# Edge counting in graph attention: the third one-hot of each window fetched as rows of a unit matrix by indirect DMA, and three staging buffers for the counts

**Profile.** One profiled execution on the slowest core, in us unless ns is written; L12 is line 12 of the kernel. 1 busy time (PEld: TensorE's weight loads), 2 busy tenths in 40 slices (PEclk: granted clock), 3 DMA queues, 4 the chain that ended last, 5 costly groups with the idle time before them and its releaser, 6 DMA issues.

```text
span 2191.8 us, 53903 instructions
## 1 busy us (share of the span) xinstructions
PE 1751.5 (80%) x15435; PEld 1486.3 (68%) x15435; DVE 1593.2 (73%) x3401; ACT 1231.8 (56%) x2104; POOL 1149.6 (52%) x1202
## 2 busy tenths in 40 slices
PE   5668888876777647888888888888888888888887
PEld 3446667765566436777777777777777777777764
DVE  5779999776767855777777777776777676776776
ACT  4034787888888444555555555555555554555541
POOL 5124566665555135665565556655565555655630
PEclk9999999988788879999999999999999999999999
DMA  3124677778877253334434434443344333433321
GB/s 93 23 59 90 127 140 139 148 142 144 143 137 141 63 160 106 107 109 109 107 107 109 111 106 108 109 110 103 108 110 107 110 106 104 108 109 109 106 55 30
DMA packets 141710, 236.32 MB, mean 108 GB/s; under 512 B 27965, under 2 KB 92561, under 8 KB 141626
## 3 DMA queue, kind: packets, MB, share of 16 engines
q0 software_dynamic: 49632, 142.89, 26.9%
q1 hardware_dynamic: 91994, 92.45, 18.8%
HBM read 185.52 MB, written 10.66 MB: 90 GB/s over the span
## 4 chain that ended last, share of the span: by engine, by line
PE 52%; issue 8%; another core or an unknown queue 2%; DVE 1%; ACT 1%; DMA 0%; POOL 0%; ACTq 0%; DVEq 0%; POOLq 0%
PE ps L1268 11%; PE ps L1262 10%; PE ps L1263 9%; PE ps L1246 8%; PE psA L1280 5%; PE ps L1241 4%; PE ps L1254 4%; PE ps L990 1%; PE ps L1001 0%; PE ps L998 0%; ACT h_hi L1313 0%; PE psA L1009 0%; DVE x L1062 0%; DMA ga<-table_a,idx 0%
## 5 line engine op out<-in xcount | busy, mean ns | idle before, releaser
L1217 POOL DMA_INDIRECT ga<-table_a,idx x784 | 775.3, 989 | 532.0 <-PE ps L1268 292.3
L1317 ACT ACTIVATE h<-ps 128x512 bf16<-128x512 f32 x392 | 234.0, 597 | 557.8 <-PE ps L1268 511.0
L1262 PE MATMUL ps<-wm_hi,h_hi 128*128 128x256 f32 x1568 | 434.8, 308 | 65.3 <-issue 47.9
L615 POOL DMA_INDIRECT head_n<-scr_eye,row_at x250 | 284.1, 1136 | 325.2 <-PE psC L664 227.4
L1403 DVE SCALAR_TENSOR_TENSOR rest<-ps,h 128x512 f32<-128x512 f32 x392 | 270.8, 691 | 249.6 <-ACT h L1317 221.8
L1263 PE MATMUL ps<-wm_lo,h_hi 128*128 128x256 f32 x1568 | 398.0, 285 | 21.4 <-issue 20.5
L1262 PEld LDWEIGHTS ps<-wm_hi,h_hi 128*128 128x128 f32 x1568 | 302.2, 193 | 118.0 <-issue 76.9
L1268 PE MATMUL ps<-wm_hi,h_lo 128*128 128x256 f32 x1568 | 291.4, 289 | 87.9 <-issue 85.0
L1263 PEld LDWEIGHTS ps<-wm_lo,h_hi 128*128 128x128 f32 x1568 | 303.1, 193 | 37.8 <-issue 36.6
L1268 PEld LDWEIGHTS ps<-wm_hi,h_lo 128*128 128x128 f32 x1568 | 229.1, 192 | 102.4 <-issue 100.8
L1397 DVE SCALAR_TENSOR_TENSOR h_lo<-ps,h_hi 128x512 fp32r<-128x512 f32 x392 | 265.6, 691 | 35.6 <-ACT h_hi L1313 20.3
(11 more groups left out here) (193 smaller groups left out, 2490.7 us busy)
## 6 DMA issues: line engine op xcount, KB each, us to landing
dstb<-scr_dst SPq DMA_DIRECT2D x196, 126.0 KB
cnt<-stage SPq DMA_DIRECT2D x125, 195.3 KB
cnt<-stage SPq DMA_DIRECT2D x125, 109.9 KB
ga<-table_a,idx POOLq DMA_INDIRECT x784
bw<-table_b SPq DMA_DIRECT2D x196, 63.0 KB
table_b<-cnt SPq DMA_DIRECT2D x12, 336.0 KB
head_n<-scr_eye,row_at POOLq DMA_INDIRECT x250
table_a<-pr SPq DMA_DIRECT2D x12, 224.0 KB
```

The costliest lines, as they stand in the source:

```text
L615: pool.indirect_dma_start(head_n[:, w % HEADS, s, :], None, scr_eye, bass.IndirectOffsetOnAxis(ap=row_at[:, w % ROWS_AT, s:s + 1], axis=0) ...
L1217: pool.indirect_dma_start(ga[:, u, k, :], None, table_a, bass.IndirectOffsetOnAxis(ap=idx[:, u, k:k + 1], axis=0)).then_inc(gathered[u][k] ...
L1262: pe.matmul(ps2[q][:, t % 2, :], hi, w_hi[:, k, :], start=False, stop=True, skip_group_check=True)
```

**Timings so far.**

| | us |
|---|---|
| time before, median of 3 runs (lowest to highest) | 2196.77 (2195.44 to 2197.61) |
| the profiled execution, its own time | 2193.59 |
| the profiled execution, span of the core | 2191.8 |
| TensorE / VectorE / ScalarE / GpSimd busy | 1751.5 / 1593.2 / 1231.8 / 1149.6 |

**Computes.**

```python
x = layernorm(x + attention(x, edges))                     # <- the change acts here
x = layernorm(x + edge_network(x, src, dst))

def attention(node_states, edges):                         # edges = (src, dst)
    h = node_states @ kernel
    edge_states = h[edges].reshape(E, 2 * units)
    scores = leaky_relu(edge_states @ kernel_attention, 0.2)[:, 0]
    scores_exp = exp(clip(scores, -2.0, 2.0))
    tgt = edges[:, 0]
    denom = segment_sum(scores_exp, tgt, n_nodes)
    alpha = scores_exp / (denom[tgt] + EPS)
    return segment_sum(h[edges[:, 1]] * alpha[:, None], tgt, n_nodes)
```

**Change tried.** The third right one-hot of a window's head is no longer made by ScalarE. GpSimd issues a third indirect DMA per window for it, from `scr_eye` into one of three `third_n` buffers, after the copy of the next window's row numbers and after a wait for the window three back to be summed. The row numbers are now copied from the float keys `edge_keys` (three per window, from float to integer) instead of the integer table `n_idx`, which goes. The `stage` buffers for evicted counts grow from two to three, and the waits on their stores with them.

```diff
@@ -31,7 +31,8 @@
 RING = 4
 KEYS = TILES + 6
 HEADS = 3
-ROWS_AT = HEADS + 1
+STAGES = 3
+ROWS_AT = HEADS + 2
 PACK = 1024
 
 
@@ -254,7 +255,7 @@
             step(dve.memset(T.edge_keys[:, :, TILES:KEYS], -1.0))
             step(dve.memset(T.row_keys[:, 1, KEYS - 1:KEYS], -1))
             step(dve.memset(T.win_tab[:, NWIN:NWIN + WPB], 0))
-            step(dve.memset(T.n_idx[:, TILES:KEYS], 0))
+            step(dve.memset(T.edge_keys[:, 1, TILES:KEYS], 0.0))
 
             dve.wait_ge(dst_edges_in, 48)
             step(dve.tensor_copy(keys[:, 3, :], e_dst[:, :]))
@@ -304,7 +305,6 @@
             dve.wait_ge(keys_read, ACT_TILES)
             step(dve.tensor_copy(T.row_keys[:, 0, :], T.edge_keys[:, 0, :]))
             step(dve.tensor_copy(T.row_keys[:, 1, 0:KEYS - 1], T.edge_keys[:, 0, 1:KEYS]))
-            step(dve.tensor_copy(T.n_idx[:, 0:TILES], T.edge_keys[:, 1, 0:TILES]))
             dve.wait_ge(tables_back, 64)
             step(dve.tensor_copy(T.base_i[0:1, :], T.base_row[0:1, :]))
             step(dve.tensor_reduce(T.passes_f[0:1, :], prow[0:1, :], AX.X, ALU.max))
@@ -400,14 +400,13 @@
         acc = sb("acc", [BLK, NBLK, W2], fp32)
         head_m = sb("head_m", [P, HEADS, WME, HEAD], bf16)
         head_n = sb("head_n", [P, HEADS, GATHERED, SWE], bf16)
-        third_n = sb("third_n", [P, 2, SWE], bf16)
-        apart = sb("apart", [P, SWE], bf16)
+        third_n = sb("third_n", [P, HEADS, SWE], bf16)
         ring_m = sb("ring_m", [P, RING, WME, TPT], bf16)
         ring_n = sb("ring_n", [P, RING, TPT, SWE], bf16)
         block_keys = sb("block_keys", [P, 2, 2 * KEYS], i16)
-        row_at = sb("row_at", [P, ROWS_AT, GATHERED], i32)
+        row_at = sb("row_at", [P, ROWS_AT, HEAD], i32)
         caps = sb("caps", [BLK, 2], fp32)
-        stage = sb("stage", [P, 2, SWE], fp32)
+        stage = sb("stage", [P, STAGES, SWE], fp32)
         psC = [ctx.enter_context(nc.psum_tensor(f"psC{i}", [P, 2, 512], fp32)) for i in range(2)]
         psO = [ctx.enter_context(nc.psum_tensor(f"psO{i}", [P, 512], fp32)) for i in range(2)]
         psX = ctx.enter_context(nc.psum_tensor("psX", [P, 512], fp32))
...
@@ -539,7 +537,7 @@
 
         @block.sync
         def _(sp):
-            for s in range(2):
+            for s in range(STAGES):
                 sp.sem_inc(stage_out[s], 32)
 
             def body(t, v):
@@ -550,8 +548,8 @@
                         sp.sem_inc(sp_order, 1)
                     sp.wait_ge(bank_read, t * (BPT * WPB) + w + 3)
                     sp.sem_inc(sp_order, 1)
-                    sp.dma_start(cnt[u * WIN:u * WIN + ROWS_A, (v + 1) % 2, :], stage[0:ROWS_A * SBLK, w % 2, 0:SW]).then_inc(stage_out[w % 2], 16)
-                    sp.dma_start(cnt[u * WIN + ROWS_A:(u + 1) * WIN, (v + 1) % 2, :], stage[ROWS_A * SBLK:WM, w % 2, 0:SW]).then_inc(stage_out[w % 2], 16)
+                    sp.dma_start(cnt[u * WIN:u * WIN + ROWS_A, (v + 1) % 2, :], stage[0:ROWS_A * SBLK, w % STAGES, 0:SW]).then_inc(stage_out[w % STAGES], 16)
+                    sp.dma_start(cnt[u * WIN + ROWS_A:(u + 1) * WIN, (v + 1) % 2, :], stage[ROWS_A * SBLK:WM, w % STAGES, 0:SW]).then_inc(stage_out[w % STAGES], 16)
             blocks(sp, body)
 
             sp.wait_ge(prob_ready, 4 + 2 * (NBLK - 1))
@@ -597,7 +595,7 @@
             def rows_of(w, u):
 
                 first = pool.snap(pool.snap(regs[u % WPB], min_val=0, max_val=PACK * TILES) >> 10, min_val=0, max_val=TILES - 1)
-                pool.tensor_copy(row_at[:, w % ROWS_AT, :], T.n_idx[:, bass.ds(first, GATHERED)]).then_inc(row_ready, 1)
+                pool.tensor_copy(row_at[:, w % ROWS_AT, :], T.edge_keys[:, 1, bass.ds(first, HEAD)]).then_inc(row_ready, 1)
 
             pool.reg_load(regs[0:1], T.win_tab[0:1, 0:1])
             rows_of(0, 0)
@@ -615,6 +613,10 @@
                         pool.indirect_dma_start(head_n[:, w % HEADS, s, :], None, scr_eye,
                                                 bass.IndirectOffsetOnAxis(ap=row_at[:, w % ROWS_AT, s:s + 1], axis=0)).then_inc(gathered[w % HEADS][s], 16)
                     rows_of(w + 1, u + 1)
+                    pool.wait_ge(window_summed, w + 1)
+                    pool.sem_inc(pool_order, 1)
+                    pool.indirect_dma_start(third_n[:, w % HEADS, :], None, scr_eye,
+                                            bass.IndirectOffsetOnAxis(ap=row_at[:, w % ROWS_AT, GATHERED:HEAD], axis=0)).then_inc(third_in[w % HEADS], 16)
                     if v == -1 and u == 1:
                         clear()
                     if v == 0 and u == 0:
@@ -677,9 +679,9 @@
 
             def after(t, v, u):
                 w = (v + 1) * WPB + u
-                pe.wait_ge(third_ready, t * (BPT * WPB) + w + 2)
+                pe.wait_ge(third_in[w % HEADS], 16 * (w // HEADS) + 16)
                 for k in range(2):
-                    last = pe.matmul(psC[w % 2][0:WME, k, 0:HALF], head_m[:, w % HEADS, :, GATHERED], third_n[:, w % 2, k * HALF:(k + 1) * HALF],
+                    last = pe.matmul(psC[w % 2][0:WME, k, 0:HALF], head_m[:, w % HEADS, :, GATHERED], third_n[:, w % HEADS, k * HALF:(k + 1) * HALF],
                                      start=False, stop=True, skip_group_check=True)
                 last.then_inc(window_summed, 1)
             blocks(pe, windows(pe, "pe", head, tile, after))
@@ -721,45 +723,22 @@
         @block.scalar
         def _(act):
             act.sem_inc(bank_read, 2)
-            regs = [act.alloc_register(f"act_win{i}") for i in range(WPB)]
-
-            def apart_of(u, made):
-
-                third = act.snap(act.snap(regs[u % WPB], min_val=0, max_val=PACK * TILES) >> 10, min_val=0, max_val=TILES - 1) + GATHERED
-                act.wait_ge(third_ready, made + 1)
-                act.activation(apart[:, :], T.iota_n[:, :], ACT.Square, bias=T.edge_keys[:, 1, bass.ds(third, 1)], scale=-1.0).then_inc(apart_ready, 1)
-
-            def third_hot(w, made):
-
-                act.wait_ge(apart_ready, made + 1)
-                act.activation(third_n[:, w % 2, :], apart[:, :], ACT.Relu, bias=1.0, scale=-1.0).then_inc(third_ready, 1)
-
             def exp(b):
 
                 slot = pr[:, (b + 1) % PR, :]
                 act.wait_ge(capped_ready, b + 1)
                 act.activation(slot, slot, ACT.Exp, bias=caps[:, 1:2], scale=-1.0).then_inc(exp_ready, 1)
 
-            act.reg_load(regs[0:1], T.win_tab[0:1, 0:1])
-            act.sem_inc(third_ready, 1)
-            apart_of(0, 0)
-            third_hot(0, 0)
-
             def body(t, v):
                 slot = pr[:, (v + 2) % PR, :]
                 b = t * BPT + v + 1
 
-                made = t * (BPT * WPB) + (v + 1) * WPB + 1
-                act.reg_load(regs[1:WPB], T.win_tab[0:1, bass.ds(made, WPB - 1)])
-                act.reg_load(regs[0:1], T.win_tab[0:1, bass.ds(made + WPB - 1, 1)])
                 for u in range(WPB):
                     w = (v + 1) * WPB + u
-                    apart_of(u + 1, made + u)
                     act.wait_ge(window_summed, t * (BPT * WPB) + w + 1 + HEADS)
-                    act.wait_ge(stage_out[w % 2], t * (BPT * WPB * 16) + 32 * (w // 2) + 32)
-                    act.activation(stage[0:WME, w % 2, :].rearrange("p (k n) -> p k n", k=2), psC[w % 2][0:WME, :, 0:HALF], ACT.Copy,
+                    act.wait_ge(stage_out[w % STAGES], 32 * (w // STAGES) + 32)
+                    act.activation(stage[0:WME, w % STAGES, :].rearrange("p (k n) -> p k n", k=2), psC[w % 2][0:WME, :, 0:HALF], ACT.Copy,
                                    accum_out=T.edges_of[0:WME, bass.ds(t * (BPT * WPB) + w, 1)]).then_inc(bank_read, 1)
-                    third_hot(w + 1, made + u)
                     if u == EXP_AT and v >= 0:
                         exp(v)
                     if u == LOW_AT:
@@ -832,9 +811,9 @@
 
                 slot = pr[:, (v + 1) % PR, slice(*PROB_CUTS[part])]
                 if part == 0:
-                    for s in range(2):
-                        stored = ((v + 1) * WPB - 1 - s) // 2 + 1
-                        dve.wait_ge(stage_out[s], t * (BPT * WPB * 16) + 32 * stored + 32)
+                    for s in range(STAGES):
+                        stored = ((t * BPT + v + 1) * WPB - 1 - s) // STAGES + 1
+                        dve.wait_ge(stage_out[s], 32 * stored + 32)
                     dve.wait_ge(exp_ready, t * BPT + v + 1)
                 dve.tensor_tensor(slot, slot, cnt[0:BLK, v % 2, slice(*PROB_CUTS[part])], ALU.mult).then_inc(prob_ready, 1)
 
...
```

More of the change, by code:

```diff
@@ L436, in attention @@
         row_ready = sem("row_ready")
-        apart_ready = sem("apart_ready")
-        third_ready = sem("third_ready")
+        third_in = [sem(f"third_in{i}") for i in range(HEADS)]
         gathered = [[sem(f"row_in{i}_{k}") for k in range(GATHERED)] for i in range(HEADS)]
@@ L444, in attention @@
         bank_read = sem("bank_read")
-        stage_out = [sem(f"stage_out{i}") for i in range(2)]
+        stage_out = [sem(f"stage_out{i}") for i in range(STAGES)]
```

(1 more changed line is left out.)

**Effect.** Run time went up by 3.0%.

The kernel after takes 2264.11 us (median of 9 runs, 2247.35 to 2275.9), the kernel before 2196.2 us (10 runs): ratio 1.0296, 95% interval 1.0268 to 1.0324. The profiled execution has a span of 2249.4 us against 2191.8. The loss lies in the loop over windows: in the profiled executions the last eviction starts at 778.3 us instead of 715.5 us.

What follows compares the result with a forecast made beforehand. After the change, GpSimd (4.64 us per window) and the DMA engines (4.46 us) were to be nearly full: 4.75 us per window, 0.29 us more over 78 windows, 23 us in all, giving 2219 us, range 2176 to 2255.

Steps and rivals of the forecast that it cites:

- the direction: Whole kernel: predicted slower, 2219 us, with chances slower 0.65, same 0.08, faster 0.27.
- ScalarE's relief: Second half of the attention: the change takes 1.53 us per window from ScalarE, which does not turn into time by itself.
- the second half: Attention from about 350 to 700 us: 4.46 us per window, paced by ScalarE with 4.1 us of work.
- the two loads: Second half, per window with a third gather: GpSimd 4.64 us with issue gaps, DMA engines 4.46 us.
- the waits on top of the fullest engine: Second half: sixteen DMA engines are never all busy, so 4.75 us per window, 0.29 us more than before.
- the earlier windows: VectorE-bound windows in slices 3 to 6: little change expected on balance.
- The other side: Second half: packet times shrink, gathers take 0.95 us, GpSimd needs 4.1 us per window; about 2173 us (faster 0.27).

**Why the prediction had the direction and missed the size.**

**The main cause.** The change made the kernel slower by 68 us because of the third indirect gather per window on GpSimd: with that gather left out and all else kept, the kernel takes 2180 us, with it 2264 us, before the change 2196 us. So the gather, with the waits that belong to it, takes 84 us. The rest of the change, ScalarE's relief above all, is worth 16 us without the gather, and the relief is worth nothing with it: when ScalarE was made to do its two activations as well, the time was 2261 us.

**What held.** The forecast said that ScalarE's relief doesn't turn into time, because the work goes to GpSimd and to the DMA engines, which are nearly as full. ScalarE did pace the second half before: TensorE's longest wait for another engine there, 400 to 650 us, was for ScalarE's third one-hot (busy us, mean ns | idle before).

```profile
L682 PE MATMUL psC<-third_n,head_m 128*126 128x313 bf16 x110 | 30.8, 368 | 33.1 <-ACT third_n L735 29.7 <-issue 2.8
```

But it did so by little: without the third gather, with ScalarE relieved, a window falls from 4.47 us only to 4.27 us, as GpSimd is next. The sums of the two loads held as well. A gather was to cost the DMA engines 0.92 us and cost 0.88 us; the DMA engines were to need 4.46 us per window and needed 4.4 us. GpSimd was to need 4.64 us and needed 4.70 us: gathers 3.47 us (3.42 forecast), casts 0.47 (0.38), and 0.76 us of gaps that stand also where nothing is waited for (0.84).

**What failed first: the waits on top of the fullest engine.** The forecast put a window at 4.75 us, that is 0.11 us above GpSimd's need, for the reason that the sixteen DMA engines are never all busy. No run shows that reason as it stands; 4.46 of 4.75 us would be a DMA share of 0.94, and the share measured was 0.89. A window took 5.01 us: GpSimd waited for 0.31 us per window. Over the last 81 windows a window went from 4.47 to 5.01 us, which is 44 us where the forecast had 23 us for 78. The allowance was not only too small, its mechanism was missing too. With the third gather cut to a twentieth of its bytes and VectorE's passes cut short, GpSimd needed about 3.9 us per window and the DMA share was 0.81, and a window still took 4.75 us. The pace was not the need of the fullest engine and a little more.

**What failed too: the earlier windows.** They were expected to come out even, since VectorE paces them. In the profiled execution they lost 19 us by the 44th window, 3 us of it ahead of the first eviction. Without the third gather that loss is gone (the 44th eviction starts at 353.2 us, against 353.4 us before and 372.8 us after). With a GpSimd memset in the gather's place, behind the same wait, it comes back (374.6 us), so it needs neither the gather's bytes nor its landing. As the memset slows VectorE too, what makes the loss there was not separated.

**The other side** of the forecast, shorter gathers and packet times that shrink with three staging buffers, hardly came: a gather kept GpSimd for 1.15 us as before (1.14 us), and its DMA time went from 0.92 to 0.88 us. The third staging buffer did take away most of the eviction's wait for stores (38.0 us before, 6.9 us after), but that is worth nothing here: with two buffers the time is 2260 us.

**Why no single relief gives the 84 us back.** A twentieth of the third gather's bytes brought 15 us, though the DMA share fell from 0.89 to 0.77; GpSimd stayed as full. VectorE's passes cut short, which let GpSimd's gathers fall from 1.15 to 0.98 us, brought 24 us (one run), and the DMA share rose to 0.93. Both together brought 26 us, though neither was full any more, and a fourth buffer for the gathered one-hots on top of it at most 5 us more. So 58 of the 84 us remain when neither GpSimd's time nor the DMA engines are full. GpSimd's time by itself, a memset of 1.04 us in the gather's place that TensorE doesn't wait for, cost 42 us in all; in the later windows it took the time of one from 4.27 to 4.56 us, where the gather takes it to 5.01 us. That is rough, as the memset slows VectorE and is shorter than the gather with its gap. But a good part of the loss comes only with a third gather that TensorE waits for.

**What stays open** is the mechanism of that part. The traces show one thing that goes with it: with a third gather, 36 to 66% of TensorE's recorded increments come over 0.5 us after their matmul's end, the latest 9.8 us, and the eviction and GpSimd do start only then; without it 1 to 3%. Whether these late increments cause the loss or go with another cause, why a third gather should delay them, and whether not the matmuls themselves end later than the profile models them, no run here shows. In the early windows they are rare (none of 19 recorded between 110 and 200 us, 3 of 29 between 200 and 300 us), so they don't explain the 19 us there. A kernel in which TensorE doesn't wait for the third gather was not tried.

**What to carry to other kernels.**

Before work is moved off the engine that sets the pace, add it to the busy time, the fixed gaps and the stretching of the engine that is to take it, in the stretch where it counts: GpSimd had 2.66 us busy in a window of 4.46 us and looked half idle, and a gather of 1.14 us with the gaps made that a need of 4.70 us. Then treat the need of the fullest engine as a lower bound: here the window took 5.01 us. Leaving a part out prices it at once (2264 to 2180 us); relieving one load at a time gave 15 and 24 us, which by itself would have cleared each of them wrongly. Where several loads come near the pace together, don't add up what each relief brings: cut them together (26 us here, not 39 us), and look for who waits then.

**What the runs showed of the hardware that was not expected.**

GpSimd's gathers are stretched while VectorE runs passes with two SBUF inputs: 1.15 us mean with the passes, 0.98 us with passes of 16 columns. In the kernel without the third gather, where two gathers a window met the same passes, they took 1.29 us. The Trainium skill, SBUF — State Buffer, section "SBUF: two separate sides", says that GpSimd and VectorE share a port pair that one of them holds for a whole instruction, and that a VectorE instruction with two SBUF inputs takes it too, though only against a GpSimd instruction that reads SBUF. A gather here takes its row numbers from SBUF, and the trace agrees in the direction.

The mean DMA share can hide how full the busiest engines are. In the kernel after, the number of packets in flight between 300 and 690 us is 15 to 17 for 56% of the time, 9 or 10 for 13%, and under nine for 4% (before: 41, 20 and 11%). The Trainium skill, DMA: Bandwidth & Descriptors, section "Why a DMA increments its semaphore by 16 and not by 1", says that a transfer runs on the largest number of engines up to 16 that divides both sides' slowest dimension. The second store of a window goes from 45 partitions to nine rows, so by an estimate from that rule nine engines carry it, and these carry a share of the first store as well; the many moments with 9 or 10 packets fit this. The trace doesn't name the engines.

By the profile's records, TensorE's increments can reach the waiting engines several microseconds after the end of the matmul that makes them, in one case five of them within 0.3 us, while the recorded ones of the other engines come within 0.02 us. The matmuls' ends are modelled, so this may also be late matmuls; that the waiting engines start only then is measured.
